# One weight plane moved from the first pass over the edges to the second

## The chip, the cores and the metric

The program runs on one core of one Trainium2 chip. The metric is the device time of one execution in microseconds (us). The kernel before was timed three times: the median is 6517.93 us, the lowest 6517.58, the highest 6518.69.

## What is computed

Four graph layers follow each other on 3125 nodes of 128 features and 100,000 edges that are sorted by destination. Each layer is behind a layer norm and is added to `x`. What matters here is that three of the layers see the edges only through matrices of source node by destination node:

```python
# layer 0: a softmax of beta * edge_weight over the edges of one source
ex  = exp(e - segment_max(e, src)[src]);  p = ex / segment_sum(ex, src)[src]
h   = segment_sum(norm_h[src] * p[:, None], dst)
# layer 1 (twice): attention, in which each edge counts once
out = segment_sum(alpha[:, :, None] * h[src], dst)
# layer 2 (three times): graph convolution with the edge weights
deg = segment_sum(edge_weight, dst);  norm = dinv[src] * edge_weight * dinv[dst]
agg = segment_sum(norm[:, None] * xl[src], dst) + b
```

Layer 3 gathers rows by relation and has no part in the change.

## The kernel before

**Planes.** The nodes are 25 tiles of 128. `ac_dram` holds, for each source tile, three planes of 128 sources by 3200 destinations: plane 0 the sum of the edge weights, plane 1 the count of edges, plane 2 the sum of the edges' shares (the exponentials of layer 0). A cell is a pair of a destination tile and a source tile; there are 625. The edges are sorted into chunks of 128 that belong to one cell each, 1408 chunks in all, with empty chunks in front.

**One chunk.** For 128 edges DVE makes one-hot matrices: `from_` has a one at each edge's source, `to` at its destination (`is_equal` of the constant row `m.iota` with a column of node numbers). A copy of `to` can be multiplied by a number per edge. PE then adds `from_`ᵀ·`to` to the cell's place in PSUM. Eight chunks are one turn, so there are 176 turns; sixteen turns are one block, and there are 11 blocks. `from_` and `to` are rings of three turns: DVE waits for `summed` before it writes the turn that is three ahead.

**The build, `source_tops` (from line 538).** POOL first sorts the edges with indirect DMAs into `cells_dram` (line 523, `sort_edges`) and counts what has landed. SP loads the rows of a block (line 600) when enough has landed (line 596), and afterwards moves the tables by which DVE and PE find the largest edge weight of each source (`look` on PE, `peak` on DVE, `tops_of` for a range of blocks: once ahead of the last block and once at the end). `mark` (line 670) makes one turn of `to` and `from_`, with node numbers that lie in PSUM (`tp`), and multiplies `to` by the weights. PE (line 786) sums 256 columns, weights beside counts. ACT moves two cells at a time: eviction to `stage` (line 737), clearing (line 746), and two stores from ACT's own queue (line 750), 128 rows of two planes each. PE has eight cells in PSUM and waits for `freed` before it starts on a cell whose place isn't cleared.

**Shares and the second pass.** `edge_shares` works out each edge's share and keeps it in `m.share_col`. `dense` (line 910) goes through the same chunks again: DVE makes `to` and `from_` (lines 973 and 974), now from node numbers in SBUF (`m.ends_col`), POOL multiplies `to` by the shares (line 927), PE sums 128 columns (line 1009), ACT evicts and clears (lines 957 and 962), and SP stores plane 2 (line 935). `l0_sum` reads plane 2 next. Plane 0 is first read in layer 2, plane 1 in layer 1. The order of the instructions on each engine is that of the code.

Of the kernel before, what the change touches and what calls it, by code (L numbers as in the profile page):

```python
# [8 lines left out]
ALU = mybir.AluOpType  # L9
# [92 lines left out]
def at(i, n=1):  # L102
    return bass.ds(i, n)
# [434 lines left out]
def source_tops(nc, m):  # L538
# [3 lines left out]
    with phase(nc) as (sb, ps, sem, block_):  # L542
# [14 lines left out]
        from_, to = sb("from", [P, RING, BB, P]), sb("to", [P, RING, BB, 2, P])  # L557
        stage, fresh, zeros_b = sb("stage", [P, STAGES, 2, 2, P]), sb("fresh", [P, 4, 2, P]), sb("zeros_b", [P, 512], BF16)
# [56 lines left out]
        def _(dve):  # L615
            v = nc.vector
            step = Chain(dve, d_)
            v.memset(fresh[:, :, :, :], 0.0).then_inc(cleared, 1)
            v.memset(zeros_b[:, :], 0.0).then_inc(cleared, 1)
            dve.wait_ge(cleared, 2)  # L620
            v.tensor_copy(fresh[:, 2, 1, :], m.ident[:, :])
            dve.wait_ge(zeroed, 1)
            v.tensor_copy(total[:, P:2 * P], m.ident[:, :]).then_inc(cleared, 1)
# [46 lines left out]
            def mark(n):  # L670

                b, cols = n % RING, slice(n % (P // BB) * BB, n % (P // BB) * BB + BB)
                if n >= RING:
                    dve.wait_ge(summed, (n - RING + 1) * BB)
                v.tensor_tensor(to[:, b, :, 1, :], mid(m.iota[:, :], BB), bc(tp[:, 1, cols], P), ALU.is_equal).then_inc(marked, 1)
                v.tensor_tensor(from_[:, b, :, :], mid(m.iota[:, :], BB), bc(tp[:, 0, cols], P), ALU.is_equal).then_inc(marked, 1)
                dve.wait_ge(marked, 3 * n + 1)
                v.tensor_tensor(to[:, b, :, 0, :], to[:, b, :, 1, :], bc(tp[:, 2, cols], P), ALU.mult).then_inc(marked, 1)  # L678
# [42 lines left out]
        def _(act):  # L721
# [6 lines left out]
            for i, cs in enumerate(HALVES):  # L728
# [6 lines left out]
                if i >= STAGES:  # L735
                    act.wait_ge(stored[slot], 32 * (i // STAGES))
                nc.scalar.activation(stage[:, slot, 0:n, :, :].rearrange("p c k d -> p (c k d)"), total[:, spot * FULL:(spot + n) * FULL],  # L737
                                     ACT.Copy).then_inc(evicted, 1)
# [4 lines left out]
                if q < NCELLS:  # L743
                    on = [(q + k) // NT == (q + k) % NT for k in range(2)]
                    one = 1 if on[1] else 2 if on[0] else 0
                    nc.scalar.activation(total[:, spot * FULL:(spot + 2) * FULL], fresh[:, one:one + 2, :, :].rearrange("p c k d -> p (c k d)"),
                                         ACT.Copy).then_inc(freed, 2)
                for k, c in enumerate(cs):
                    d, t = c // NT, c % NT
                    act.dma_start(m.ac_dram[t][:, 0:2, d * P:(d + 1) * P], stage[:, slot, k, :, :]).then_inc(stored[slot], 16)  # L750
# [4 lines left out]
        def _(pe):  # L755
# [19 lines left out]
            def sum_turn(n):  # L775

                for k in range(n * BB // G, (n + 1) * BB // G):
                    word, need = ahead
                    if k * G % BB == 0:
                        pe.wait_ge(marked, 3 * (n + 1))  # L780
                    pe.wait_ge(freed, need)
                    pe.nop(nofuse=True)
                    for c in range(G):
                        u = (k * G + c) % BB
                        spot = pe.snap(((word >> (3 * c)) & (SPOTS - 1)) * FULL, min_val=0, max_val=(SPOTS - 1) * FULL)
                        nc.tensor.matmul(total[:, at(spot, FULL)], from_[:, n % RING, u, :],  # L786
                                         to[:, n % RING, u, :, :].rearrange("p k d -> p (k d)"), start=False, stop=False, skip_group_check=True).then_inc(summed, 1)
# [17 lines left out]
            def turn_block(n):  # L805

                pe.wait_ge(rows_in[n % 2], 16 * (n // 2 + 1))
                pe.wait_ge(copied, 2 * n)
                pe.wait_ge(marked, 3 * TURN * n)
# [100 lines left out]
def dense(nc, m):  # L910

    with phase(nc) as (sb, ps, sem, block_):
        from_, to = sb("from", [P, RING, BB, P]), sb("to", [P, RING, BB, 2, P])
        stage = sb("stage", [P, STAGES, 2, P])
        zeros, zeros_b, zeroed = sb("zeros", [P, 2, P]), sb("zeros_b", [P, 512], BF16), sem("zeroed")
# [7 lines left out]
        def _(pool):  # L923
            for n in range(TURNS):
                b, cols = n % RING, slice(n * BB, (n + 1) * BB)
                pool.wait_ge(marked, 2 * n + 1)
                nc.gpsimd.tensor_tensor(to[:, b, :, 1, :], to[:, b, :, 0, :], bc(m.share_col[:, cols], P), ALU.mult).then_inc(weighed, 1)  # L927

        @block.sync
        def _(sp):  # L930
            for i, cs in enumerate(HALVES):
                sp.wait_ge(evicted, i + 1)
                for c in cs:
                    d, t = c // NT, c % NT
                    sp.dma_start(m.ac_dram[t][:, 2, d * P:(d + 1) * P], stage[:, i % STAGES, c % 2, :]).then_inc(stored[i % STAGES], 16)
# [4 lines left out]
        def _(act):  # L940
# [7 lines left out]
            for i, cs in enumerate(HALVES):  # L948
# [35 lines left out]
        def _(pe):  # L984
# [1064 lines left out]
```

## Time and profile before

| | us |
|---|---|
| median of the timed runs | 6517.93 |
| the profiled execution | 6503.04 |
| its span | 6501.7 |
| PE busy in it | 4801.9 |
| DVE busy | 4218.8 |
| POOL busy | 2059.2 |
| ACT busy | 1688.3 |

The mean granted clock of PE over the span is 0.79 of 2.4 GHz. Busy shares are means over stages: in some of them DVE is the engine that the others wait for, in some PE, and at the end of the span POOL gathers rows alone. What a change in one stage is worth has to be read in that stage. PE's busy time counts the passes' modelled ends, so it isn't the time in which the array computes.

### The profile page before, as it was taken

The numbers are of one execution on the slowest core, as the hardware profiler recorded it, in microseconds if no ns is written. First come the engines' busy times: TensorE is split into PE (matmuls) and PEld (weight loads), VectorE is DVE, ScalarE is ACT, GpSimd is POOL, SyncE is SP. The second block draws the span as 40 slices with busy tenths as digits, with TensorE's granted clock in tenths as the row PEclk, the third lists the DMA queues.
The fourth block names the chain that finished last, engine by engine and source line by source line (L and its number), as shares of the span: only waits on it lengthen the run. The fifth ranks groups of instructions, "written<-read, shape, count | busy, mean of one in ns | idle before, by whom it ended". The sixth has DMA issues, their size and how long they took to land. (4 is left out here: it accounts for less than half of the span.)

```text
span 6501.7 us, 67517 instructions
## 1 busy us (share of the span) xinstructions
PE 4801.9 (74%) x18820; PEld 2990.0 (46%) x18820; DVE 4218.8 (65%) x4727; ACT 1688.3 (26%) x2460; POOL 2059.2 (32%) x1810
## 2 busy tenths in 40 slices
PE   3788886455777788998888797888878877444443
PEld 1355553233666654984333397333334433333333
DVE  6799986767655556898999899899970020111112
ACT  0100344440013532444555400445530003000000
POOL 1677777300666630000000000000000002777776
PEclk7599997785898888558999955999989988555555
DMA  3011444337002354552333365333336656122222
GB/s 60 14 20 40 102 118 117 97 112 285 1 25 62 103 199 162 162 162 95 111 112 114 121 184 155 99 110 114 114 122 255 252 195 181 52 53 53 53 53 56
DMA packets 634283, 730.34 MB, mean 112 GB/s; under 512 B 106364, under 2 KB 566426, under 8 KB 614728
## 3 DMA queue, kind: packets, MB, share of 16 engines
q1 hardware_dynamic: 411814, 588.06, 28.8%
q10 hardware_dynamic: 170000, 81.96, 4.4%
q0 software_dynamic: 52144, 56.00, 3.6%
q8 instruction: 203, 3.33, 0.2%
q14 instruction: 122, 0.99, 0.1%
HBM read 542.42 MB, written 183.38 MB: 112 GB/s over the span
## 5 line engine op out<-in xcount | busy, mean ns | idle before, releaser
L1211 POOL DMA_INDIRECT ring<-rel_dram,rel_pair x806 | 765.9, 950 | 3357.6 <-POOLq L68 3112.4
L786 PE MATMUL total<-to,from 128*128 128x256 f32 x2816 | 778.6, 417 | 247.5 <-DVE to L678 142.0
L1814 PE MATMUL sums<-acc,hw 128*64 128x392 f32 x2144 | 746.5, 504 | 137.9 <-DVE acc L1748 137.5
L1291 PE MATMUL total<-ring,onehot 128*128 128x128 f32 x1612 | 416.1, 439 | 583.6 <-DMA ring<-rel_dram,rel_pair 583.0
L523 POOL DMA_INDIRECT cells_dram<-rec,place x742 | 715.6, 964 | 226.0 <-issue 216.3
L786 PEld LDWEIGHTS total<-to,from 128*128 128x128 f32 x2816 | 522.1, 200 | 509.7 <-issue 450.7
L1009 PE MATMUL total<-to,from 128*128 128x128 f32 x2816 | 603.8, 352 | 160.1 <-issue 145.2
L1246 DVE TENSOR_SCALAR onehot<-iota,loc_pair 128x128 f32<-128x128 f32 x806 | 180.0, 287 | 815.0 <-PE total L1291 815.0
L927 POOL TENSOR_TENSOR to<-to,acc 128x1024 f32<-128x1024 f32 x176 | 494.7, 2811 | 658.7 <-DVE to L973 658.7
L1291 PEld LDWEIGHTS total<-ring,onehot 128*128 128x128 f32 x1612 | 357.8, 325 | 641.8 <-issue 641.7
L1009 PEld LDWEIGHTS total<-to,from 128*128 128x128 f32 x2816 | 472.4, 223 | 292.2 <-issue 264.5
L1814 PEld LDWEIGHTS sums<-acc,hw 128*64 128x64 f32 x2144 | 269.5, 138 | 580.9 <-issue 306.8
L973 DVE TENSOR_TENSOR to<-iota,acc 128x1024 f32<-128x1024 f32 x176 | 236.4, 1343 | 321.1 <-PE total L1009 317.2
L1814 PE MATMUL sums<-p,hw 128*64 128x392 f32 x1056 | 375.8, 499 | 61.4 <-DVE p L1748 61.3
L1672 ACT ACTIVATE acc<-acc,a_src 128x1568 f32<-128x1568 f32 x200 | 320.5, 1602 | 352.1 <-DVE acc L1709 352.1
L1672 ACT ACTIVATE h<-h,a_src 128x1568 f32<-128x1568 f32 x200 | 320.4, 1602 | 351.9 <-DVE h L1709 351.9
L1879 PE MATMUL total<-strip,xl 128*128 128x512 f32 (+1 forms) x1050 | 403.6, 547 | 1.6 <-ACT xl L1886 1.6
L1709 DVE SCALAR_TENSOR_TENSOR h<-steep,a_src,flat 128x1568 f32<-128x1568 f32 x200 | 366.8, 1834 | 41.7 <-ACT steep L1639 41.7
L737 ACT ACTIVATE stage<-total 128x512 f32<-128x512 f32 x313 | 186.7, 597 | 793.2 <-PE total L786 746.3
L1561 DVE CUSTOM_DVE_ANT_0 acc<-row,mask 128x3136 f32<-128x3136 f32 x100 | 342.3, 3423 | 67.5 <-ACT mask L1491 59.1
L1709 DVE SCALAR_TENSOR_TENSOR acc<-steep,a_src,flat 128x1568 f32<-128x1568 f32 x200 | 366.6, 1833 | 0.0
L1561 DVE CUSTOM_DVE_ANT_0 dump<-row,mask 128x3136 f32<-128x3136 f32 x100 | 342.2, 3422 | 6.2 <-ACT mask L1491 4.1
(360 smaller groups left out, 6528.6 us busy)
## 6 DMA issues: line engine op xcount, KB each, us to landing
strip<-ac_dram SPq DMA_DIRECT2D x100, 1600.0 KB, 6.4
count<-ac_dram SPq DMA_DIRECT2D x200, 784.0 KB, 4.2
ac_dram<-stage ACTq DMA_DIRECT2D x625, 128.0 KB
lo_row<-lo_dram SPq DMA_DIRECT2D x44, 1024.0 KB, 6.7
h<-ac_dram SPq DMA_DIRECT2D x26, 1600.0 KB, 8.3
ac_dram<-stage SPq DMA_DIRECT2D x625, 64.0 KB, 1.6
acc<-ac_dram SPq DMA_DIRECT2D x24, 1600.0 KB, 8.3
rel_dram<-rows SPq DMA_DIRECT2D x25, 1024.0 KB, 5.4
```

The lines of the kernel that those rows point to most:

```text
L523: pool.indirect_dma_start(m.cells_dram[:, :], bass.IndirectOffsetOnAxis(ap=m.place[:, j:j + 1], axis=0), m.rec[:, j, :], None).then_inc(mo ...
L786: nc.tensor.matmul(total[:, at(spot, FULL)], from_[:, n % RING, u, :], to[:, n % RING, u, :, :].rearrange("p k d -> p (k d)"), start=False ...
L927: nc.gpsimd.tensor_tensor(to[:, b, :, 1, :], to[:, b, :, 0, :], bc(m.share_col[:, cols], P), ALU.mult).then_inc(weighed, 1)
L973: v.tensor_tensor(to[:, b, :, 0, :], mid(m.iota[:, :], BB), bc(m.ends_col[:, 1, cols], P), ALU.is_equal).then_inc(marked, 1)
L1009: nc.tensor.matmul(spots[:, at(spot), 0:P].rearrange("p o n -> p (o n)"), from_[:, n % RING, u, :], to[:, n % RING, u, 1, :], start=False, ...
L1211: pool.indirect_dma_start(ring[:, j % SLOTS, :], None, m.rel_dram[:, :], bass.IndirectOffsetOnAxis(ap=m.rel_pair[:, j:j + 1], axis=0)).the ...
L1291: last = nc.tensor.matmul(total[:, at(col, D)], onehot[:, j % U, :], ring[:, j % SLOTS, :], start=False, stop=False, skip_group_check=True)
L1561: v.tensor_tensor_reduce(dump[i % 2][:, 0:2 * HALF], row[:, k, 0:2 * HALF], mask[T % MASKS][:, 0:2 * HALF], 1.0, -BIG, ALU.add, ALU.max, t ...
L1672: nc.scalar.activation(z[n % 4], z[n % 4], ACT.Exp, bias=a_src[:, 1, t, k:k + 1]).then_inc(exped, 1)
L1709: v.scalar_tensor_tensor(z[n % 4], steep[:, i % 2, kk, :], a_src[:, 0, t, k:k + 1], flat[:, i % 2, kk, :], ALU.add, ALU.max).then_inc(peak ...
L1814: last = nc.tensor.matmul(psum[kk * 2 * HC:(kk + 1) * 2 * HC, banks(i) + q, 0:PIECE], hw[:, t, k, :], p[n % 3][:, piece], start=t == 0, st ...
L1879: last = nc.tensor.matmul(total[:, cols], xl[:, t, :], into[:, cols], start=t == 0, stop=t == NT - 1)
```

## The change

The multiplication by the edge weights, and with it plane 0, leaves the build and goes to `dense`. The build then sums 128 columns, counts alone, and stores plane 1. In `dense`, `to` has three parts: part 2 is the one-hot matrix, part 1 its product with the shares (POOL), part 0 its product with the weights, a new operation on DVE that reads `m.w_col`. PE sums 256 columns there, and SP stores planes 0 and 2 together. The rings, the number of turns and the slots of `stage` stay.

```diff
@@ source_tops
-        from_, to = sb("from", [P, RING, BB, P]), sb("to", [P, RING, BB, 2, P])
+        from_, to = sb("from", [P, RING, BB, P]), sb("to", [P, RING, BB, P])
...
-                v.tensor_tensor(to[:, b, :, 1, :], mid(m.iota[:, :], BB), bc(tp[:, 1, cols], P), ALU.is_equal).then_inc(marked, 1)
+                v.tensor_tensor(to[:, b, :, :], mid(m.iota[:, :], BB), bc(tp[:, 1, cols], P), ALU.is_equal).then_inc(marked, 1)
                 v.tensor_tensor(from_[:, b, :, :], mid(m.iota[:, :], BB), bc(tp[:, 0, cols], P), ALU.is_equal).then_inc(marked, 1)
-                dve.wait_ge(marked, 3 * n + 1)
-                v.tensor_tensor(to[:, b, :, 0, :], to[:, b, :, 1, :], bc(tp[:, 2, cols], P), ALU.mult).then_inc(marked, 1)
...
-                nc.scalar.activation(stage[:, slot, 0:n, :, :].rearrange("p c k d -> p (c k d)"), total[:, spot * FULL:(spot + n) * FULL],
-                                     ACT.Copy).then_inc(evicted, 1)
+                nc.scalar.activation(stage[:, slot, 0:n, :], spots[:, spot:spot + n, 0:P], ACT.Copy).then_inc(evicted, 1)
...
-                    act.dma_start(m.ac_dram[t][:, 0:2, d * P:(d + 1) * P], stage[:, slot, k, :, :]).then_inc(stored[slot], 16)
+                    act.dma_start(m.ac_dram[t][:, 1, d * P:(d + 1) * P], stage[:, slot, k, :]).then_inc(stored[slot], 16)
...
-                        pe.wait_ge(marked, 3 * (n + 1))
+                        pe.wait_ge(marked, 2 * (n + 1))
...
-                        nc.tensor.matmul(total[:, at(spot, FULL)], from_[:, n % RING, u, :],
-                                         to[:, n % RING, u, :, :].rearrange("p k d -> p (k d)"), start=False, stop=False, skip_group_check=True).then_inc(summed, 1)
+                        nc.tensor.matmul(total[:, at(spot, P)], from_[:, n % RING, u, :], to[:, n % RING, u, :],
+                                         start=False, stop=False, skip_group_check=True).then_inc(summed, 1)
@@ dense
-                pool.wait_ge(marked, 2 * n + 1)
-                nc.gpsimd.tensor_tensor(to[:, b, :, 1, :], to[:, b, :, 0, :], bc(m.share_col[:, cols], P), ALU.mult).then_inc(weighed, 1)
+                pool.wait_ge(marked, 3 * n + 1)
+                nc.gpsimd.tensor_tensor(to[:, b, :, 1, :], to[:, b, :, 2, :], bc(m.share_col[:, cols], P), ALU.mult).then_inc(weighed, 1)
...
-                    sp.dma_start(m.ac_dram[t][:, 2, d * P:(d + 1) * P], stage[:, i % STAGES, c % 2, :]).then_inc(stored[i % STAGES], 16)
+                    sp.dma_start(m.ac_dram[t][:, 0:PLANES:2, d * P:(d + 1) * P], stage[:, i % STAGES, c % 2, :, :]).then_inc(stored[i % STAGES], 16)
...
-                nc.scalar.activation(stage[:, i % STAGES, 0:n, :], spots[:, spot:spot + n, 0:P], ACT.Copy).then_inc(evicted, 1)
+                nc.scalar.activation(stage[:, i % STAGES, 0:n, :, :].rearrange("p c k d -> p c (k d)"), spots[:, spot:spot + n, 0:2 * P], ACT.Copy).then_inc(evicted, 1)
...
-                    nc.scalar.activation(spots[:, spot:spot + 2, 0:P], zeros[:, :, :], ACT.Copy).then_inc(freed, 2)
+                    nc.scalar.activation(spots[:, spot:spot + 2, 0:2 * P], zeros[:, :, :], ACT.Copy).then_inc(freed, 2)
...
-                v.tensor_tensor(to[:, b, :, 0, :], mid(m.iota[:, :], BB), bc(m.ends_col[:, 1, cols], P), ALU.is_equal).then_inc(marked, 1)
+                v.tensor_tensor(to[:, b, :, 2, :], mid(m.iota[:, :], BB), bc(m.ends_col[:, 1, cols], P), ALU.is_equal).then_inc(marked, 1)
                 v.tensor_tensor(from_[:, b, :, :], mid(m.iota[:, :], BB), bc(m.ends_col[:, 0, cols], P), ALU.is_equal).then_inc(marked, 1)
+                dve.wait_ge(marked, 3 * n + 1)
+                v.tensor_tensor(to[:, b, :, 0, :], to[:, b, :, 2, :], bc(m.w_col[:, cols], P), ALU.mult).then_inc(marked, 1)
...
-                    nc.tensor.matmul(spots[:, at(spot), 0:P].rearrange("p o n -> p (o n)"), from_[:, n % RING, u, :], to[:, n % RING, u, 1, :],
-                                     start=False, stop=False, skip_group_check=True).then_inc(summed, 1)
+                    nc.tensor.matmul(spots[:, at(spot), 0:2 * P].rearrange("p o n -> p (o n)"), from_[:, n % RING, u, :],
+                                     to[:, n % RING, u, 0:2, :].rearrange("p k d -> p (k d)"), start=False, stop=False, skip_group_check=True).then_inc(summed, 1)
```

On DVE in the build, where block 0's first turn follows the preparation of its rows (`tp` is the PSUM tile with the node numbers and weights), the kernel before has three operations a turn:

```order
L668 COPY acc<-tp 128x128
L675 TENSOR_TENSOR to<-iota,tp 128x8x128
L676 TENSOR_TENSOR from<-iota,tp 128x1024
L678 TENSOR_TENSOR to<-to,tp 128x8x128 [waits marked_1653]
L675 TENSOR_TENSOR to<-iota,tp 128x8x128
```

and the changed kernel two:

```order
L668 COPY acc<-tp 128x128
L675 TENSOR_TENSOR to<-iota,tp 128x1024
L676 TENSOR_TENSOR from<-iota,tp 128x1024
L675 TENSOR_TENSOR to<-iota,tp 128x1024
L676 TENSOR_TENSOR from<-iota,tp 128x1024
```

The multiply by the weights is gone there.

On DVE in `dense`, from its start (`acc` holds the columns of node numbers, weights and shares), the kernel before alternates two marks, and from the fourth turn on the first of them waits for PE (`summed`):

```order
L977 MEMSET zeros_b 128x256
L973 TENSOR_TENSOR to<-iota,acc 128x8x128 [waits zeroed_33396]
L974 TENSOR_TENSOR from<-iota,acc 128x1024
L973 TENSOR_TENSOR to<-iota,acc 128x8x128
L974 TENSOR_TENSOR from<-iota,acc 128x1024
L973 TENSOR_TENSOR to<-iota,acc 128x8x128
L974 TENSOR_TENSOR from<-iota,acc 128x1024
L973 TENSOR_TENSOR to<-iota,acc 128x8x128 [waits summed_33401]
```

The changed kernel has a third operation between the marks of one turn and those of the next:

```order
L975 MEMSET zeros_b 128x256
L969 TENSOR_TENSOR to<-iota,acc 128x8x128 [waits zeroed_33044]
L970 TENSOR_TENSOR from<-iota,acc 128x1024
L972 TENSOR_TENSOR to<-to,acc 128x8x128 [waits marked_33048]
L969 TENSOR_TENSOR to<-iota,acc 128x8x128
L970 TENSOR_TENSOR from<-iota,acc 128x1024
L972 TENSOR_TENSOR to<-to,acc 128x8x128 [waits marked_33048]
```

The first mark of a turn, which POOL waits for, now stands behind the multiply of the turn before.

On ACT in the build, one pair of cells before:

```order
L737 ACTIVATE stage<-total 128x512
L724 TENSOR_LOAD ends_row
L724 ISA x2
L746 ACTIVATE total<-fresh 128x512
L750 DMA ac_dram<-stage 128x2x128 x2
```

and in the changed kernel:

```order
L735 ACTIVATE stage<-total 128x256
L722 TENSOR_LOAD ends_row
L722 ISA x2
L743 ACTIVATE total<-fresh 128x2x128
L746 DMA ac_dram<-stage 128x128 x2
```

The order is the same; the activations have half the columns and each store one plane of two.

## Rows read from the trace of the kernel before

**Rows 1.** costliest groups (page): count | busy us, mean ns | idle
```profile
L786 PE MATMUL total<-to,from 128*128 128x256 f32 x2816 | 778.6, 417 | 247.5 <-DVE to L678 142.0
```

**Rows 2.** waits of SP's queue, 261 to 1240: total us, times, longest
```profile
SPq L596 <- POOLq L521: 76.3, 3, 36.5
```

**Rows 3.** time line of SP, 855 to 1120: start, us, what
```profile
979.86 0.35 SPq L600 DMA_DIRECT2D rows<-cells_dram  x1
...
1108.25 0.35 SPq L600 DMA_DIRECT2D rows<-cells_dram  x1
```

**Rows 4.** stretches: us, busy PE PEld DVE ACT POOL, clock, DMA, rate
```profile
600.00:700.00 100.00, 89.30 (x346) 57.08 (x345) 95.00 (x114) 23.98 (x40) 75.92 (x80) 0.97 0.32 72
...
1108.00:1240.00 132.00, 89.12 (x283) 50.08 (x284) 86.49 (x107) 70.72 (x118) 72.68 (x76) 0.85 0.51 131
...
1310.00:1432.00 122.00, 85.90 (x288) 50.00 (x288) 72.27 (x78) 75.30 (x126) 0.00 (x0) 0.93 0.51 148
...
2200.00:2370.00 170.00, 133.77 (x600) 107.01 (x600) 83.35 (x71) 107.54 (x294) 100.27 (x36) 0.80 0.41 117
```

**Rows 5.** time line of ACT, 1320 to 1330 us
```profile
1321.88 0.60 ACT L737 ACTIVATE stage<-total 128x512 f32<-128x512 f32 x1 [0.41 <-PE total L786]
1322.58 0.60 ACT L746 ACTIVATE total<-fresh 128x512 f32<-128x512 f32 x1
1322.59 0.89 ACTq L750 DMA_DIRECT2D ac_dram<-stage  x2
1323.58 0.60 ACT L737 ACTIVATE stage<-total 128x512 f32<-128x512 f32 x1 [0.41 <-issue]
```

**Rows 6.** line L737, blocks 9 and 10: ns min/median/max, first, last start
```profile
L737 ACT ACTIVATE stage<-total x59: 597/597/600, 1125.1 to 1235.9; 128x512 f32<-128x512 f32 x59
...
L737 ACT ACTIVATE stage<-total x65: 384/597/599, 1313.8 to 1430.2; 128x512 f32<-128x512 f32 x64, 128x256 f32<-128x256 f32 x1
```

**Rows 7.** line L973 over the whole span
```profile
L973 DVE TENSOR_TENSOR to<-iota,acc x176: 1224/1226/2917, 1602.1 to 2352.8; 128x1024 f32<-128x1024 f32 x176
```

**Rows 8.** time line of DVE, 2000 to 2010 us
```profile
2004.02 1.23 DVE L973 TENSOR_TENSOR to<-iota,acc 128x1024 f32<-128x1024 f32 x1 [1.70 <-PE total L1009]
...
2008.24 1.23 DVE L973 TENSOR_TENSOR to<-iota,acc 128x1024 f32<-128x1024 f32 x1 [1.86 <-PE total L1009]
```

**Rows 9.** time line of DVE, 1603 to 1618 us
```profile
1603.24 1.22 DVE L974 TENSOR_TENSOR from<-iota,acc 128x1024 f32<-128x1024 f32 x1
1604.38 2.92 DVE L973 TENSOR_TENSOR to<-iota,acc 128x1024 f32<-128x1024 f32 x1
1607.22 1.21 DVE L974 TENSOR_TENSOR from<-iota,acc 128x1024 f32<-128x1024 f32 x1
1608.35 2.91 DVE L973 TENSOR_TENSOR to<-iota,acc 128x1024 f32<-128x1024 f32 x1
```

**Rows 10.** time line of POOL, 1603 to 1618 us
```profile
1603.41 2.80 POOL L927 TENSOR_TENSOR to<-to,acc 128x1024 f32<-128x1024 f32 x1 [399.86 <-DVE to L973]
1607.37 2.81 POOL L927 TENSOR_TENSOR to<-to,acc 128x1024 f32<-128x1024 f32 x1 [1.16 <-DVE to L973]
```

**Rows 11.** time line of DVE, 285 to 300 us
```profile
285.72 1.21 DVE L676 TENSOR_TENSOR from<-iota,tp 128x1024 f32<-128x1024 f32 x1
286.85 1.21 DVE L678 TENSOR_TENSOR to<-to,tp 128x1024 f32<-128x1024 f32 x1
```

**Rows 12.** lines L962 (whole span) and L957 (from 2200 us)
```profile
L962 ACT ACTIVATE total<-zeros x309: 387/388/390, 1812.3 to 2363.6; 128x256 f32<-128x256 f32 x155
...
L957 ACT ACTIVATE stage<-total x149: 271/384/385, 2199.7 to 2366.0; 128x256 f32<-128x256 f32 x148, 128x128 f32<-128x128 f32 x1
```

**Rows 13.** the stores' issues, lines L750 and L935, over the whole span
```profile
L750 ACTq DMA_DIRECT2D ac_dram<-stage x625: 366/491/2959, 533.5 to 1430.7; - x157
...
L935 SPq DMA_DIRECT2D ac_dram<-stage x625: 319/432/1792, 1812.1 to 2367.6; - x157
```

**Rows 14.** time line of PE, 600 to 612 us
```profile
599.64 4.37 PE L786 MATMUL total<-to,from 128*128 128x256 f32 x16
```

More of the change, by code:

```diff
@@ L556, in source_tops @@
         gap_i, gap, first, blank = sb("gap_i", [KB, 1], I32), sb("gap", [KB, 1]), sb("first", [KB, 1]), sb("blank", [KB, 1])
-        from_, to = sb("from", [P, RING, BB, P]), sb("to", [P, RING, BB, 2, P])
-        stage, fresh, zeros_b = sb("stage", [P, STAGES, 2, 2, P]), sb("fresh", [P, 4, 2, P]), sb("zeros_b", [P, 512], BF16)
+        from_, to = sb("from", [P, RING, BB, P]), sb("to", [P, RING, BB, P])
+        stage, fresh, zeros_b = sb("stage", [P, STAGES, 2, P]), sb("fresh", [P, 4, P]), sb("zeros_b", [P, 512], BF16)
         total = ps("total", [P, 4 * 512])
@@ L617, in _ @@
             step = Chain(dve, d_)
-            v.memset(fresh[:, :, :, :], 0.0).then_inc(cleared, 1)
+            v.memset(fresh[:, :, :], 0.0).then_inc(cleared, 1)
             v.memset(zeros_b[:, :], 0.0).then_inc(cleared, 1)
             dve.wait_ge(cleared, 2)
-            v.tensor_copy(fresh[:, 2, 1, :], m.ident[:, :])
+            v.tensor_copy(fresh[:, 2, :], m.ident[:, :])
             dve.wait_ge(zeroed, 1)
-            v.tensor_copy(total[:, P:2 * P], m.ident[:, :]).then_inc(cleared, 1)
+            v.tensor_copy(total[:, 0:P], m.ident[:, :]).then_inc(cleared, 1)
             v.sem_inc(freed, SPOTS)
@@ L745, in _ @@
                     one = 1 if on[1] else 2 if on[0] else 0
-                    nc.scalar.activation(total[:, spot * FULL:(spot + 2) * FULL], fresh[:, one:one + 2, :, :].rearrange("p c k d -> p (c k d)"),
-                                         ACT.Copy).then_inc(freed, 2)
+                    nc.scalar.activation(spots[:, spot:spot + 2, 0:P], fresh[:, one:one + 2, :], ACT.Copy).then_inc(freed, 2)
                 for k, c in enumerate(cs):
                     d, t = c // NT, c % NT
-                    act.dma_start(m.ac_dram[t][:, 0:2, d * P:(d + 1) * P], stage[:, slot, k, :, :]).then_inc(stored[slot], 16)
+                    act.dma_start(m.ac_dram[t][:, 1, d * P:(d + 1) * P], stage[:, slot, k, :]).then_inc(stored[slot], 16)
             for k in range(STAGES):
@@ L808, in turn_block @@
                 pe.wait_ge(copied, 2 * n)
-                pe.wait_ge(marked, 3 * TURN * n)
+                pe.wait_ge(marked, 2 * TURN * n)
                 for c in range(3):
@@ L912, in dense @@
     with phase(nc) as (sb, ps, sem, block_):
-        from_, to = sb("from", [P, RING, BB, P]), sb("to", [P, RING, BB, 2, P])
-        stage = sb("stage", [P, STAGES, 2, P])
-        zeros, zeros_b, zeroed = sb("zeros", [P, 2, P]), sb("zeros_b", [P, 512], BF16), sem("zeroed")
+        from_, to = sb("from", [P, RING, BB, P]), sb("to", [P, RING, BB, 3, P])
+        stage = sb("stage", [P, STAGES, 2, 2, P])
+        zeros, zeros_b, zeroed = sb("zeros", [P, 2, 2 * P]), sb("zeros_b", [P, 512], BF16), sem("zeroed")
         total = ps("total", [P, 8 * 512])
@@ L1001, in _ @@
                 if k * G % BB == 0:
-                    pe.wait_ge(marked, 2 * (n + 1))
+                    pe.wait_ge(marked, 3 * (n + 1))
                     pe.wait_ge(weighed, n + 1)
```

## The prediction

> **What bounds the kernel now.** I read the page first for the two passes over the edges, then the engine table by stretches, then what the SP queue waits for, then the time lines of ACT, DVE and POOL inside each pass. The reader is to see that the two halves of the change fall into stretches with different limits.
>
> The build, `source_tops`, runs beside POOL's scatter of the edges. Its matrix line is L786, with 2816 passes, two for every chunk of 128 edges [rows 1]; that of the second pass, `dense`, is L1009. A block of 16 turns may start only when its rows are in `cells_dram`, so when the scatter has passed it. SP waited for exactly that three times, 76.3 us in all [rows 2], and its loads of the rows of block 8 and block 9 stand at 979.86 and 1108.25 us [rows 3]; blocks count from 0 and the last is 10. What blocks 0 to 7 gain is waited away before block 8, and what block 8 gains before block 9. Only from 1108 us on does a faster build move the end. There, in blocks 9 and 10, PE is busy 89.1 of 132 us and 85.9 of 122 us, DVE 86.5 and 72.3 [rows 4], and neither is the limit. ACT's time line is: eviction (L737) at 1321.88, clearing (L746) at 1322.58, two stores issued by ACT's own queue from 1322.59 for 0.89 us, the next eviction at 1323.58 [rows 5]. The loop takes 1.70 us a pair of cells, ACT's engine works 1.2 of it, and the rest is the queue, which issues the stores one after the other before it can look at the next pair. Blocks 9 and 10 have 59 and 65 evictions, from 1125.1 to 1235.9 and 1313.8 to 1430.2 us [rows 6]: 110.8 and 116.4 us, where 58 and 64 gaps of 1.70 would be 98.6 and 108.8. The rest are hiccups.
>
> In `dense`, 176 turns of 8 chunks, the first mark of the first turn starts at 1602.1 and that of the last at 2352.8 us [rows 7], so a turn takes 750.7/175 = 4.29 us. In the middle of it DVE waits for PE 1.70 and 1.86 us a turn [rows 8]. So PE's pace counts there, and DVE seems to have room for one more operation of 1.2 us. The start of the stage says otherwise. Before PE holds DVE up, the same mark (L973) takes 2.92 and 2.91 us instead of 1.23, and its partner (L974) starts at 1603.24 and 1607.22 [rows 9]; from long mark to long mark it is 3.97 us (1604.38 to 1608.35). POOL's multiply starts at 1603.41 and 1607.37, takes 2.80 and 2.81 us, and ends at 1606.21 and 1610.18 [rows 10]; the long marks end 1.09 and 1.08 us behind that, about one mark's own length. So DVE's marks and POOL's multiply don't run beside each other. Mark, mark, and a part of POOL's span that is its own follow in turn: two marks at the 1.14 us from start to start (1603.24 to 1604.38) leave 3.97 - 2.28 = 1.69 us for POOL. The rest of its 2.81 us is waiting for the second mark.
>
> **What the change removes.** (1) In the build, 176 multiplies L678, 1.13 us from start to start [rows 11]. In blocks 0 to 8 that is hidden by the scatter. Without that cover, 144 turns at 1.13 us would be 163 us at most, less what PE then holds back. In blocks 9 and 10 one a block is on the path, the first turn, since later marks run ahead of ACT: 2 x 1.13 = -2.3 us. (2) The evictions and clearings halve from 512 to 256 columns, 0.60 to about 0.39 us, as L962 and L957 of `dense` show [rows 12]. The loop is set by the queue behind the eviction, so I cost this at zero; if the clearing's 0.21 us did reach the path, it would be -26 us over 124 pairs. (3) The stores become one plane instead of two. A store of one plane takes SP's queue 0.319 us at least and 0.432 in the median to issue (L935), one of two planes takes ACT's 0.366 and 0.491 (L750) [rows 13]; the two stores of a pair are one of each (0.89 us with the gap) [rows 5]. That ACT issues one plane at SP's times is an estimate. A pair saves 0.047 + 0.059 = 0.106 us, and 59 + 65 pairs 13.2 us. (4) The hiccups are 12.2 + 7.6 = 19.8 us; the long issues that cause part of them (up to 2.96 us) should come half as often with half the packets, an estimate: I take -8, between 0 and -15. Sum of the build: -2.3 - 13.2 - 8 = -24 us, bounds -2 and -57. The tile maximum scans around block 10 and the share stage stay as they are.
>
> **What it adds to `dense`.** (5) One DVE multiply a turn, `to` by `w_col`, with both operands in SBUF like the marks. The trace of before has no such operation beside POOL. Below, it costs nothing: it fits DVE's 1.70 us of waiting. Above, it is one more link of the chain: 3.97 + 1.13 = 5.10 us a turn. I take the upper end, because L973 and L974 have the same form (two SBUF operands, 128 x 1024, 1.2 us alone) and stand in that chain. PE needs the multiply, POOL's product and both marks before a turn. Behind the multiply on DVE are queued the marks of the next turn, and POOL waits for the first of those.
> The Trainium skill, page "SBUF — State Buffer", section "Who interferes with whom", says that a VectorE instruction with two SBUF inputs contends with a GpSimd instruction that reads SBUF, that the lock is exclusive and that the later one blocks fully. By it the multiply is in the chain; by the bare durations (three DVE operations of 1.2 us under 4.29) it is free. The trace agrees with the rule for the marks: 2.92 us against 1.23. No run here shows it for the multiply.
> The last turn's mark then starts at 1602.1 + 175 x 5.10 = 2494.6, 141.8 us later than now. Behind it now lie 2366.0 - 2352.8 = 13.2 us to the last eviction [rows 7, 12], because DVE runs up to three turns ahead. Then PE stands right behind: 1.14 + 2.96 for mark and POOL (1607.22 to 1610.18), 1.2 for the multiply, 4.4 for PE and an estimated 0.5 to the eviction, 10.2 together. So +141.8 - 3.0 = +139 us.
> (6) PE's moving operand grows from 128 to 256 columns. In the build 16 such passes took 4.37 us [rows 14], with the clock granted at 0.97 in that stretch [rows 4], under 5.10, so hidden; without that cover 0.1 a turn, 18 us. (7) ACT's eviction and clearing become 0.60 each, so a pair takes 0.69 + 0.60 = 1.29 us at most (1321.88 to 1322.58, then 0.60). With one chunk a cell, 4 pairs a turn, that is 5.2 against DVE's 5.10; if ACT's instructions overlap as DVE's do (1.22 us long, 1.14 apart), it is a little less. The last 149 evictions now take 166 us [rows 12], 1.12 each. I add 5 us for jitter between two such equal rates, between 0 and 36: SP's long issues, up to 1.79 us [rows 13], may come twice as often with twice the packets. (8) SP issues two planes, 0.86 us a pair against 1.28, hidden; four slots of `stage` last 5 us. (9) The granted clock was 0.80 in the last stretch [rows 4]; at 5.1 us a turn PE has slack for such dips. Sum of `dense`: +139 + 5 = +144, bounds 0 (all of it hidden) and +175.
>
> **Sum.** The profiled execution took 6503.0 us (span 6501.7); +144 - 24 = +120 gives 6623. The median is 6517.9, 14.9 more than that execution, which I carry over: 6638 us.
>
> **The rivals.** (A) The multiply hides. For it speaks that DVE waits for PE in mid-stage; against it the 2.9 us marks. Then PE's 256 columns and ACT's 1.29 us a pair remain: 149 pairs at (1.29 - 1.12) = 25 us, and up to 0.1 us in each of some 130 earlier turns, 13 us. Net -24 + 38 = +14, 6532 us. (B) Not slower: as A, and the eviction too stays below PE's pace, since consecutive ACT instructions overlap. The place is `dense`'s last stretch; it decides in this direction if a pair costs ACT under 1.12 us and DVE's three operations stay under 4.29 us a turn. Then only the build's gain is left: 6494 us. Two ACT instructions of 0.60 us in a row already exceed 1.12. (C) The wider passes at the lower clock level become the bound: 16 passes of 4.37 us at 2.4 GHz are 8.7 us at 1.2 GHz. With half the time at each level a turn takes 5.83 us, over 100 turns 73 us more than the chain: 6711 us. Against it: in block 10 the granted clock was 0.93 with passes of this width at 85.9 us of 122 [rows 4].
>
> **How the numbers follow.** Forecast 0.84, A 0.06, B 0.04, C 0.06. A measurement of this kernel can't tell a change under about 0.2% (13 us) from none; A lies at that edge and is split between no change and slower. So faster 0.04, within 0.2% 0.03, slower 0.93. The range takes the build from -32 to -5 and `dense` from +120 to +175: 6605 to 6690; it leaves out A and B, and C's upper part.
>
> **What would show it.** In the changed profile's `dense`, DVE's first marks should be some 5.1 us apart through most of the stage, with one of the three DVE operations of each turn long (about 2.9 us) and PE waiting for DVE or POOL; the stage should end near 2486 us of the span, 24 earlier for the build and 144 later. The load of block 9's rows should stay near 1108 us; ACT's loop in blocks 9 and 10 should be 1.59 us. The forecast is wrong if DVE's idle in `dense` is still ended by PE, or if blocks 8 and 9 start earlier.

## The result and the profile after

The changed kernel is slower: its median is 6639.92 us (6634.26 to 6647.37, 4 runs), that of the kernel before in the same session 6517.76 (6511.65 to 6518.69), a ratio of 1.019 with a 95% interval of 1.0172 to 1.0208. The forecast was 6638 us. The profiled execution, 6647.37 us, is the slowest of its four; it lies 144.3 us above the profiled one of before, the medians 122.2. (DVE is VectorE, POOL is GpSimd, ACT is ScalarE, PE is TensorE, SP is SyncE; SBUF holds the operands, PSUM the sums of PE.)

| | before | after |
|---|---|---|
| `dense`, first mark to last eviction (starts) | 763.9 us | 907.2 us |
| one turn of `dense` | 4.29 us | 5.11 us |
| ACT's loop in block 10, a pair of cells | 1.70 us | 1.545 us |
| block 10, first to last eviction | 116.4 us | 104.8 us |

**`dense`.** The groups of DVE's first mark, of its multiply, of POOL's multiply and of ACT's late evictions, after (ns min/median/max, first and last start; [rows 7, 12] before):

```profile
L969 DVE TENSOR_TENSOR to<-iota,acc x176: 1210/1212/1226, 1596.2 to 2489.9; 128x1024 f32<-128x1024 f32 x176
L972 DVE TENSOR_TENSOR to<-to,acc x176: 2909/2912/2919, 1598.5 to 2492.1; 128x1024 f32<-128x1024 f32 x176
L923 POOL TENSOR_TENSOR to<-to,acc x176: 2802/2810/2813, 1597.6 to 2491.2; 128x1024 f32<-128x1024 f32 x176
...
L953 ACT ACTIVATE stage<-total x210: 378/587/601, 2202.0 to 2503.4; 128x512 f32<-128x512 f32 x105
```

The first mark moves on by (2489.9 - 1596.2)/175 = 5.107 us a turn. All 176 multiplies are long, the shortest 2.909 us; no mark is. The stage ends at 2503.4 us of the span, not near the forecast's 2486: in this execution it began only 5.9 us earlier than before. In the time lines of DVE and of POOL in mid-stage, after, DVE has no idle time:

```profile
2004.76 1.21 DVE L969 TENSOR_TENSOR to<-iota,acc 128x1024 f32<-128x1024 f32 x1
2005.89 1.21 DVE L970 TENSOR_TENSOR from<-iota,acc 128x1024 f32<-128x1024 f32 x1
2007.03 2.91 DVE L972 TENSOR_TENSOR to<-to,acc 128x1024 f32<-128x1024 f32 x1
2009.86 1.21 DVE L969 TENSOR_TENSOR to<-iota,acc 128x1024 f32<-128x1024 f32 x1
```

```profile
2006.05 2.81 POOL L923 TENSOR_TENSOR to<-to,acc 128x1024 f32<-128x1024 f32 x1 [2.30 <-DVE to L969]
2011.15 2.81 POOL L923 TENSOR_TENSOR to<-to,acc 128x1024 f32<-128x1024 f32 x1 [2.30 <-DVE to L969]
```

POOL ends at 2008.86, the multiply 1.08 us later at 2009.94: it did its own work only after POOL's. In [rows 8] DVE waited for PE here; now PE waits for the multiply, 99 times and 55.3 us in all.

**The build.** ACT in block 10, after, to be laid beside [rows 5]:

```profile
1321.39 0.38 ACT L735 ACTIVATE stage<-total 128x256 f32<-128x256 f32 x1 [0.54 <-issue]
1322.00 0.39 ACT L743 ACTIVATE total<-fresh 128x256 f32<-128x256 f32 x1 [0.23 <-ACT stage L735]
1322.02 0.81 ACTq L746 DMA_DIRECT2D ac_dram<-stage  x2
1322.93 0.38 ACT L735 ACTIVATE stage<-total 128x256 f32<-128x256 f32 x1 [0.54 <-issue]
```

From eviction to clearing it is 0.61 us (0.70 before), from there to the next eviction 0.93 (1.00 before). Evictions of block 10 (ns, first and last start), the stores' issues over the whole span ([rows 6, 13] before), and the waits of SP's queue for the scatter ([rows 2] before):

```profile
L735 ACT ACTIVATE stage<-total x65: 277/383/384, 1309.4 to 1414.2; 128x256 f32<-128x256 f32 x64, 128x128 f32<-128x128 f32 x1
...
L746 ACTq DMA_DIRECT2D ac_dram<-stage x625: 326/454/3327, 515.9 to 1414.5; - x157
...
SPq L596 <- POOLq L521: 159.8, 4, 47.8
```

SP's waiting doubled, from 76.3 to 159.8 us, and the rows of block 9 come at 1112.18 instead of 1108.25 us ([rows 3]), with the scatter itself 5.6 us later in this execution: what the earlier blocks gained is waited away. Block 9's evictions, before, after, and in the build alone of experiment 1 (its last ones lie behind the end of [rows 6], so it has 63 and not 59):

```profile
L737 ACT ACTIVATE stage<-total x63: 597/597/600, 1125.1 to 1246.4; 128x512 f32<-128x512 f32 x63
...
L735 ACT ACTIVATE stage<-total x63: 383/383/384, 1128.2 to 1242.8; 128x256 f32<-128x256 f32 x63
...
L735 ACT ACTIVATE stage<-total x63: 384/384/386, 1121.9 to 1232.5; 128x256 f32<-128x256 f32 x63
```

The stretches of [rows 4], after (us, busy PE, PEld, DVE, ACT, POOL, granted clock, DMA share, GB/s):

```profile
600.00:700.00 100.00, 84.91 (x398) 60.59 (x397) 83.32 (x105) 22.74 (x59) 75.90 (x80) 0.85 0.29 57
1111.00:1244.00 133.00, 95.30 (x302) 63.11 (x302) 74.97 (x99) 48.56 (x126) 74.92 (x78) 0.50 0.31 75
1300.00:1416.00 116.00, 90.17 (x287) 61.50 (x287) 60.19 (x77) 48.44 (x126) 0.00 (x0) 0.50 0.30 84
2202.00:2372.00 170.00, 141.16 (x533) 91.94 (x532) 170.00 (x100) 125.02 (x216) 93.64 (x34) 1.00 0.59 165
```

DVE is busy 170.00 of 170.00 us in the last of them, a stretch of `dense`. In blocks 9 and 10 the granted clock is 0.50, the lower level of 1.2 GHz, where it was 0.85 and 0.93; in the stretch of `dense` it is 1.00 instead of 0.80.

### The profile page after: what moved, and what is told of

Read it like the earlier page. It is cut to its first block and busy times, and to the rows that moved or that the text cites. A ratio compares the mean times of both kernels' runs of the same rounds, so it can differ in the third digit from the quotient of the medians.

```text
span 6646.0 us, 67517 instructions
## 1 busy us (share of the span) xinstructions
PE 4851.5 (73%) x18820; PEld 3005.8 (45%) x18820; DVE 4488.0 (68%) x4727; ACT 1685.1 (25%) x2460; POOL 2058.9 (31%) x1810
## 5 line engine op out<-in xcount | busy, mean ns | idle before, releaser
L1007 PE MATMUL total<-to,from 128*128 128x256 f32 x2816 | 750.7, 399 | 156.4 <-issue 89.2
L782 PE MATMUL total<-to,from 128*128 128x128 f32 x2816 | 647.4, 378 | 255.7 <-DVE from L676 138.5
L972 DVE TENSOR_TENSOR to<-to,acc 128x1024 f32<-128x1024 f32 x176 | 512.6, 2912 | 0.0
L1670 ACT ACTIVATE acc<-acc,a_src 128x1568 f32<-128x1568 f32 x200 | 320.5, 1603 | 352.2 <-DVE acc L1707 352.2
L690 DVE TENSOR_REDUCE top<-alike 128x4 f32<-128x512 f32 x352 | 239.1, 687 | 231.3 <-PE alike L798 230.8
```

The source lines that it names most:

```text
L782: nc.tensor.matmul(total[:, at(spot, P)], from_[:, n % RING, u, :], to[:, n % RING, u, :], start=False, stop=False, skip_group_check=True) ...
L972: v.tensor_tensor(to[:, b, :, 0, :], to[:, b, :, 2, :], bc(m.w_col[:, cols], P), ALU.mult).then_inc(marked, 1)
L1007: nc.tensor.matmul(spots[:, at(spot), 0:2 * P].rearrange("p o n -> p (o n)"), from_[:, n % RING, u, :], to[:, n % RING, u, 0:2, :].rearran ...
L1670: nc.scalar.activation(z[n % 4], z[n % 4], ACT.Exp, bias=a_src[:, 1, t, k:k + 1]).then_inc(exped, 1)
```

## The experiments

The theory: DVE instructions with two SBUF operands and POOL's multiply shut each other out, so the new multiply is a link of a serial chain. The rivals: PE's 256 columns, ACT's pair or the two-plane stores cost the time; or the multiply is slow by itself. Ratios are to the kernel before on the same chip, with 95% intervals; "`dense`" is first mark to last eviction, from starts in the profile.

| run | ratio | `dense` us |
|---|---|---|
| build alone | 0.9961 (0.9947 to 0.9975) | 760.0 |
| dense alone | 1.0222 (1.0205 to 1.0239) | 906.8 |
| no multiply on DVE | 1.0023 (1.0014 to 1.0033) | 795.4 |
| marks from PSUM | 1.0020 (1.0011 to 1.0030) | 794.6 |
| weights from PSUM | 1.0017 (1.0008 to 1.0027) | 794.9 |
| marks and weights from PSUM | 1.0017 (1.0008 to 1.0027) | 793.9 |
| no multiply on POOL (one run) | 6494.47 us beside 6499.2 | 783.1 |
| marks from PSUM, narrow clearing | 0.9991 (0.9982 to 1.0000) | 783.5 |
| build alone, one store a pair | 0.9926 (0.9911 to 0.9941) | 762.9 |
| marks and weights from PSUM, one store a pair | 0.9965 (0.9951 to 0.9979) | 795.2 |

**1. The build alone.** The changed `source_tops` with the old `dense`. Plane 0 isn't made, so its two readers take plane 1; beside the old `dense` the edit against the changed kernel is:

```diff
-    kind, into = (1, m.cnt) if first else (0, m.deg)
+    kind, into = (1, m.cnt) if first else (1, m.deg)
...
-                sp.dma_start(strip[:, t % STRIPS, :], m.ac_dram[t][:, 0, :]).then_inc(strip_in[t % STRIPS], 16)
+                sp.dma_start(strip[:, t % STRIPS, :], m.ac_dram[t][:, 1, :]).then_inc(strip_in[t % STRIPS], 16)
```

> The build of the changed kernel with the dense of the kernel before; the weight plane is left out, and the two places that read it read the count plane in its stead, which moves as many bytes. Theory (the build's gain is 15 to 21 us, and all of the loss is in dense): 6497 to 6503 us, edge_shares 124 us as before. Rival (the 9.5 us more that edge_shares took in the changed kernel's profile come from the build, for instance from the stores of its end): 6506 to 6512 us, with edge_shares at 133 us again.

6472.29 us beside 6497.04: -0.39%, that is -25 us (-16 to -34). The expected times started from a before of 6518 us, so the differences count: the theory's -15 to -21 lie inside the interval, the rival's -6 to -12 don't. From the first instruction of `edge_shares` to that of `dense` (some 6 us more than by the marks of the expectation) it took 138 us, nearly as in the changed kernel's profile (140; before 130). But it took 132 with the build of before and the new `dense`, and 126 with the new build and the marks from PSUM. So it varies by execution.

**2. `dense` alone.** The old build with the new `dense`; the weight plane is made twice.

```diff
+                dve.wait_ge(marked, 3 * n + 1)
+                v.tensor_tensor(to[:, b, :, 0, :], to[:, b, :, 2, :], bc(m.w_col[:, cols], P), ALU.mult).then_inc(marked, 1)
...
-                    sp.dma_start(m.ac_dram[t][:, 2, d * P:(d + 1) * P], stage[:, i % STAGES, c % 2, :]).then_inc(stored[i % STAGES], 16)
+                    sp.dma_start(m.ac_dram[t][:, 0:PLANES:2, d * P:(d + 1) * P], stage[:, i % STAGES, c % 2, :, :]).then_inc(stored[i % STAGES], 16)
...
```

> The build of before, three planes' work in all: it still makes the weight plane, and the changed dense makes and stores it again. Theory (the two halves of the change are independent, dense +143): 6661 us, one turn of dense 5.11 us. Rival (part of dense's loss is owed to what the build does ahead of it): under 6640.

6643.9 us, a ratio of 1.0222, +144 us; the stage 906.8 us. Against this chip's 6497 that is the theory's +143 us, and not the rival's, under +122. The two halves add: -0.39 + 2.22 = +1.83%, beside the 1.9 measured together.

**3. No multiply on DVE.** The weight plane is left zero.

```diff
-                dve.wait_ge(marked, 3 * n + 1)
-                v.tensor_tensor(to[:, b, :, 0, :], to[:, b, :, 2, :], bc(m.w_col[:, cols], P), ALU.mult).then_inc(marked, 1)
```

> The changed kernel without VectorE's multiply in dense; the weight plane is left zero, everything else (the 256 columns of PE, the two planes evicted and stored, the wide clearings) stays. Theory (the multiply is one more link of a chain in which VectorE's two-SBUF-operand instructions and POOL's multiply follow one another): without it the chain is 3.97 us a turn, under PE's pace, so VectorE waits for PE again and dense's first mark to last eviction takes 764 to 800 us instead of 907; the whole 6497 to 6533 us. Rival (the added 143 us are PE's wider passes, ACT's 1.2 us a pair or the two-plane stores): dense stays at 880 to 907 us, the whole 6610 to 6640.

`dense` falls from 907.2 to 795.4 us. So the multiply carries 112 of the 143 us. The other 31 (35 beside the build alone, 760.0) stay without it, and the whole is 0.23% above before. Both stretches below, one early in `dense` and one near its end, are of this run, then of the build alone, columns as above:

```profile
1800.00:1900.00 100.00, 93.22 (x376) 66.78 (x376) 54.37 (x47) 19.97 (x34) 65.99 (x24) 1.00 0.15 43
2230.00:2340.00 110.00, 93.26 (x346) 58.08 (x345) 50.56 (x43) 97.21 (x172) 61.74 (x22) 1.00 0.74 207
```

```profile
1800.00:1900.00 100.00, 77.72 (x375) 59.58 (x376) 54.85 (x46) 13.89 (x36) 65.88 (x24) 0.93 0.09 25
2230.00:2340.00 110.00, 86.19 (x406) 66.79 (x406) 56.75 (x48) 73.56 (x202) 67.85 (x25) 0.89 0.42 121
```

Early on PE makes 376 passes of 256 columns in 100 us, at a granted clock of 1.00, and 375 of 128, at 0.93: the wider passes cost no time. Near the end ACT is busy 97.21 of 110 us with 172 instructions, against 73.56 with 202. Two instructions are a pair of cells, so a pair takes 110/86 = 1.28 us instead of 110/101 = 1.09. ACT's evictions wait for PE only 1.1 us in this stretch, 14.9 in the build alone. There ACT's wider pair is the bound.

**4. No multiply on POOL.** The share plane is left zero.

```diff
-                nc.gpsimd.tensor_tensor(to[:, b, :, 1, :], to[:, b, :, 2, :], bc(m.share_col[:, cols], P), ALU.mult).then_inc(weighed, 1)
+            nc.gpsimd.memset(to[:, :, :, 1, :], 0.0).then_inc(weighed, 1)
...
-                    pe.wait_ge(weighed, n + 1)
```

> The changed kernel without POOL's multiply in dense; the share plane is left zero, all else stays, every VectorE operand in SBUF. Theory: with nothing to shut it out the multiply takes 1.2 us instead of 2.91, VectorE's three follow at 1.14 us, 3.4 a turn, and VectorE waits for PE; dense 795 us, the whole about 1.002 of the kernel before. Rival (the multiply is long by itself, for instance because it reads what the mark before it has just written): 2.9 us stays, and the turn is about 5.1 us.

The same DVE multiply, group by line:

```profile
L969 DVE TENSOR_TENSOR to<-to,acc x176: 1217/1219/1223, 1578.8 to 2346.9; 128x1024 f32<-128x1024 f32 x176
```

1.219 us instead of 2.912, so it isn't long by itself. `dense` came to 783.1 us, 12 below the expected 795; PE here waits for one engine less a turn, and whether that is the cause wasn't tried.

**5. Marks from PSUM.**

```diff
-        total = ps("total", [P, 8 * 512])
-        spots = total[:, :].rearrange("p (s n) -> p s n", n=512)
+        total = ps("total", [P, 4 * 512])
+        iota_p = ps("iota_p", [P, 512])
+        spots = total[:, :].rearrange("p (s n) -> p s n", n=FULL)
...
-                v.tensor_tensor(to[:, b, :, 2, :], mid(m.iota[:, :], BB), bc(m.ends_col[:, 1, cols], P), ALU.is_equal).then_inc(marked, 1)
-                v.tensor_tensor(from_[:, b, :, :], mid(m.iota[:, :], BB), bc(m.ends_col[:, 0, cols], P), ALU.is_equal).then_inc(marked, 1)
+                v.tensor_tensor(to[:, b, :, 2, :], mid(iota_p[:, 0:P], BB), bc(m.ends_col[:, 1, cols], P), ALU.is_equal).then_inc(marked, 1)
+                v.tensor_tensor(from_[:, b, :, :], mid(iota_p[:, 0:P], BB), bc(m.ends_col[:, 0, cols], P), ALU.is_equal).then_inc(marked, 1)
...
```

> The changed kernel; in dense the two marks read the row of column numbers from PSUM instead of SBUF (a copy laid there at the start), so that each has one SBUF operand only, and the sums lie two to a bank, as in the build. The multiply keeps both operands in SBUF. Theory (only VectorE instructions with two SBUF operands shut out POOL's multiply): marks stay at 1.2 us, POOL's multiply falls from 2.81 to about 1.7 us as the second mark no longer holds it, the multiply is the one instruction that still waits for POOL, about 0.5 us; VectorE's turn is 4.1 us, under PE's pace, and dense takes 764 to 800 us; the whole 6497 to 6533 us. Rival (any VectorE instruction and POOL's share SBUF, whatever their operands): turn stays 5.1 us, the whole 6640. Rival 2 (reading PSUM costs VectorE more than the lock): marks over 1.6 us, turn 4.5 to 5 us, 6560 to 6640.

DVE in mid-stage and POOL beside it:

```profile
1802.09 1.21 DVE L972 TENSOR_TENSOR from<-iota_p,acc 128x1024 f32<-128x1024 f32 x1
1803.22 2.01 DVE L974 TENSOR_TENSOR to<-to,acc 128x1024 f32<-128x1024 f32 x1
1805.15 1.22 DVE L971 TENSOR_TENSOR to<-iota_p,acc 128x1024 f32<-128x1024 f32 x1
```

```profile
1802.25 1.90 POOL L925 TENSOR_TENSOR to<-to,acc 128x1024 f32<-128x1024 f32 x1 [2.46 <-DVE to L971]
```

POOL's multiply now runs beside the second mark and takes 1.90 us (1.7 expected). DVE's multiply still waits for its end at 1804.15 and ends 1.08 us behind it. DVE's chain is 4.20 us (1802.09 to 1806.29), just under PE's pace.

**6. Weights from PSUM.** The weights are copied to PSUM once, and the sums lie two to a bank as in 5.

```diff
-                v.tensor_tensor(to[:, b, :, 0, :], to[:, b, :, 2, :], bc(m.w_col[:, cols], P), ALU.mult).then_inc(marked, 1)
+                v.tensor_tensor(to[:, b, :, 0, :], to[:, b, :, 2, :], bc(w_p[:, cols], P), ALU.mult).then_inc(marked, 1)
...
```

> The changed kernel; in dense the multiply alone reads its weights from PSUM, so it has one SBUF operand; the two marks keep both of theirs in SBUF. Theory (an instruction of VectorE is shut out by POOL's multiply, and shuts it out, only with two SBUF operands): the multiply falls from 2.91 to 1.2 us and runs beside POOL, the next turn's first mark becomes the long one instead; the chain is mark, mark, 1.69 us of POOL, 3.97 us a turn as in the kernel before, under PE's 4.27: dense 795 us and the whole 1.002 of the kernel before, no more than with the marks moved. Rival (it is the time that VectorE's three instructions and POOL's together take from the SBUF, whichever operand is where): the turn stays over 4.6 us, the whole 1.01 or more.

The group of the multiply, then DVE's first marks at the start of the stage:

```profile
L974 DVE TENSOR_TENSOR to<-to,w_p x176: 1206/1216/1218, 1581.7 to 2361.5; 128x1024 f32<-128x1024 f32 x176
```

```profile
1582.83 1.79 DVE L971 TENSOR_TENSOR to<-iota,acc 128x1024 f32<-128x1024 f32 x1
1586.80 1.78 DVE L971 TENSOR_TENSOR to<-iota,acc 128x1024 f32<-128x1024 f32 x1
1590.77 1.78 DVE L971 TENSOR_TENSOR to<-iota,acc 128x1024 f32<-128x1024 f32 x1
```

With one operand in PSUM the multiply runs beside POOL at 1.216 us. The next turn's first mark is the long one again, at 1.78 us, and the turn is 3.97 us (1582.83 to 1586.80), the chain of the kernel before. Moving one small operand takes off 112 us of `dense`.

**7. Marks and weights from PSUM.** The edits of 5 and 6 together.

> As the run with the marks from PSUM, and the multiply reads its weights from PSUM too, so no VectorE instruction of dense has two SBUF operands. Theory (two SBUF operands are what shuts POOL out): the multiply falls from 2.01 to 1.2 us, POOL's from 1.90 to about 1.7, VectorE's turn is 3.4 us and VectorE waits for PE again from the start; the whole does not move, 6500 to 6515 us on this chip where that run took 6509, since PE's 4.27 us a turn and ACT's 1.26 us a pair set the end. Rival (VectorE's turn of 4.20 us in that run still held dense up): 10 to 15 us less, about 6497.

1.0017, no different from 5 or 6: DVE waits for PE from the start (169.9 us in all), and a faster DVE is worth nothing more. POOL's multiply stays at 1.90 us, where 1.7 was expected.

**8. Narrow clearing.** The edit of 5 in the changed kernel, and the weight plane's sums are not cleared between cells.

```diff
-                    nc.scalar.activation(spots[:, spot:spot + 2, 0:2 * P], zeros[:, :, :], ACT.Copy).then_inc(freed, 2)
+                    nc.scalar.activation(spots[:, spot:spot + 2, P:2 * P], zeros[:, :, 0:P], ACT.Copy).then_inc(freed, 2)
```

> As the run with the marks from PSUM, but the clearing covers the share plane alone, 256 columns a pair instead of 512; the weight plane is not cleared between cells and so holds sums that run on. Theory (the 31 to 36 us that dense keeps when VectorE's chain is gone are ACT's pace at the end, 1.26 us a pair against 1.04 to 1.1): the pair falls to 1.05 us, dense from 795 to 764 to 772 us, the whole to 6475 to 6490. Rival (they are the two-plane stores, 204 GB/s at the end against 116 to 129, or PE's wider passes): dense stays at 790 to 795, the whole 6505 to 6512.

Only a part came: `dense` 794.6 to 783.5 us, the ratio from 1.0020 to 0.9991 (19 us). ACT near the end:

```profile
2294.32 0.60 ACT L955 ACTIVATE stage<-total 128x512 f32<-128x512 f32 x1
2295.01 0.39 ACT L960 ACTIVATE total<-zeros 128x256 f32<-128x256 f32 x1
2295.42 0.60 ACT L955 ACTIVATE stage<-total 128x512 f32<-128x512 f32 x1
2296.11 0.39 ACT L960 ACTIVATE total<-zeros 128x256 f32<-128x256 f32 x1
2297.25 0.60 ACT L955 ACTIVATE stage<-total 128x512 f32<-128x512 f32 x1 [0.76 <-DMA ac_dram<-stage]
```

Undisturbed, a pair is 1.10 us, but waits for PE and, here, for a store stand between. ACT's width is a part of the 35 us; how the rest divides between its eviction and the stores wasn't taken apart. DVE's chain of 4.20 us may also have cut the gain short, as DVE is busy 98.03 of 110 us from 2230 to 2340; narrow clearing with the weights in PSUM wasn't run.

**9. One store a pair in the build.** The build alone, with one DMA for two cells of one destination tile (300 of 313 evictions); the others keep one a cell.

```diff
...
-                    act.dma_start(m.ac_dram[t][:, 1, d * P:(d + 1) * P], stage[:, slot, k, :]).then_inc(stored[slot], 16)
+                    act.dma_start(m.ac_dram[t:t + 2, :, 1, d * P:(d + 1) * P].rearrange("t p d -> p t d"), stage[:, slot, 0:2, :]).then_inc(stored[slot], 16)
...
```

> As the run of the build alone (6472 us, counts read in place of weights), and a pair of cells that lie in one column of tiles is stored with one DMA instead of two. Theory (ACT's loop in blocks 9 and 10 is set by its queue, which issues the stores one after the other, 1.54 us a pair): one issue of 0.45 us less, loop 1.15 to 1.2 us, over 124 pairs -42 us: 6425 to 6440, and long issues about half as many. Rival (behind ACT's queue stands PE, or VectorE's looks, at nearly the same pace): -5 to -20 us, 6452 to 6467.

0.9926 against 0.9961: 23 us, nearer the rival's 20 than the theory's 42. ACT in block 10, and the group of block 10's evictions:

```profile
1321.63 0.38 ACT L740 ACTIVATE stage<-total 128x256 f32<-128x256 f32 x1
1322.24 0.39 ACT L748 ACTIVATE total<-fresh 128x256 f32<-128x256 f32 x1 [0.23 <-ACT stage L740]
1322.26 0.37 ACTq L751 DMA_DIRECT2D ac_dram<-stage  x1
1322.76 0.38 ACT L740 ACTIVATE stage<-total 128x256 f32<-128x256 f32 x1
...
1324.46 0.38 ACT L740 ACTIVATE stage<-total 128x256 f32<-128x256 f32 x1 [0.69 <-PE total L791]
```

```profile
L740 ACT ACTIVATE stage<-total x65: 278/383/385, 1281.0 to 1373.4; 128x256 f32<-128x256 f32 x64, 128x128 f32<-128x128 f32 x1
```

ACT's own loop is 1.13 us, as expected, but block 10 still takes 92.4 us (103.9 with two stores), where 64 such loops would be 72. In it ACT's evictions wait for PE 30 times, 24.7 us in all (21 times and 15.2 us with two stores). Below are that wait (total us, times, longest), from 1282 to 1373 us, and the stretch around it, columns as above; block 10 begins at 1281 us:

```profile
ACT stage L740 <- PE total L791: 24.7, 30, 1.4
...
1270.00:1372.00 102.00, 81.22 (x277) 59.23 (x278) 57.98 (x73) 47.78 (x124) 0.00 (x0) 0.50 0.31 92
```

So PE stands behind ACT's queue, as the rival has it, at a granted clock of 0.50. What holds PE itself there wasn't tried.

**10. Both repairs.** The edits of 7 and 9 in the changed kernel; the whole computation.

> The whole computation: the changed kernel with dense's VectorE operands in PSUM and one store a pair in the build. If the gains add: the build's -25 and -42 us, dense's +36: 6460 to 6475 us, a ratio of 0.995 to the kernel before, so both kernels are beaten. If the store's gain is cut short by PE: 6485 to 6505, no difference from before.

6478.56 us, 0.9965: the kernel before is beaten by 23 us (14 to 32), and by the two ratios (0.9965 and 1.019) the changed kernel by 2.2%. Beside run 7 (1.0017) the single store is worth 34 us here, 23 in 9 and 42 expected; the intervals don't tell these apart.

## Why the forecast came out, and where its steps did not

**The chain, step 5: right, and its cause shown.** Forecast 5.10 us a turn, measured 5.107. Three runs tell the mechanism from its rivals: without POOL's multiply DVE's takes 1.219 us, with an operand in PSUM 1.216, and with the operands as they were 2.912. So the multiply isn't slow by itself, and the total of SBUF traffic doesn't set the turn; what counts is two SBUF operands on DVE while POOL works. By the rule of the Trainium skill, page "SBUF — State Buffer", section "Who interferes with whom", which the forecast set beside [rows 9], the multiply had to be a link of the chain; these runs agree with it, operand by operand.

**The end of `dense`: two terms off, against each other.** Behind the last mark the forecast put 10.2 us, with PE right behind DVE; it is 2503.4 - 2489.9 = 13.5, as PE was still on earlier passes when the last multiply ended. The 5 us for jitter between ACT and DVE did not show in the turns. 893.7 + 13.5 = 907.2, forecast 892.5 + 10.2 + 5 = 907.7.

**Step 6, PE's wider passes: free**, and more so than thought: in the early stretch of experiment 3 they cost nothing even uncovered, where the forecast had 18 us. **Rival A** had the right size for the wrong reason in part: 38 us, of which 13 were PE's; measured 35 us in the profiles and 36 by the ratios (1.0017 - 0.9961), with no slowing of PE early on. Its net, +14 us, is what the runs with the multiply out of the chain show: 1.0017, +11. Rival B's condition, an ACT pair under 1.12 us, did not hold (1.28 in experiment 3), nor did rival C's: in the late stretch of `dense` the granted clock was 1.00.

**The build: the sum right (-24, measured -25), its terms not.** The loop became 0.155 us shorter, -20 us over the 126 gaps of blocks 9 and 10. Step 2 cost the shorter eviction at nothing; by the pairs shown it lets the clearing and the stores start 0.09 us earlier, some -11 us of these. Step 3's issues gave 0.07 us a pair, -9 instead of -13. Step 4 is the step that failed: the hiccups hardly shrank with the packets. With all 63 evictions of block 9 they are, before, 121.3 - 62 x 1.70 = 15.9 us there and 7.6 in block 10 (the forecast's 12.2 came from 59). After, they are 114.6 - 62 x 1.545 = 18.8 and 104.8 - 64 x 1.545 = 5.9, and in the build alone 14.8 and 5.0. So -8 was forecast, +1 and -4 measured. In the build alone -19.5 for the loop, -3.7 for the hiccups and -2.0 ahead of the blocks' first evictions (step 1, -2.3 forecast) make up the -25. Issues above 0.9 us number 39 of 625 before, 40 after and 37 in the build alone, with half as much to move in each. With half as many issues they number 6 of 325 (experiment 9) and 10 of 325 (experiment 10). They go with the number of issues rather than with what is moved; what makes one long stays open.

That the sum came out is luck in part, as step 2's missing -11 made up for what steps 3 and 4 fell short. Nor did the forecast foresee the clock in the build (step 9 is on `dense`). It fell to 0.50 in blocks 9 and 10: in block 10 a pass of 128 columns took 458 ns, one of 256 before 431, so PE gained nothing from half the columns.

**The total.** 6638 forecast, 6639.92 measured, with terms that were off by up to 11 us and cancelled; so close a hit is luck, the size of `dense`'s loss is not. That the profiled execution is 7 us above its median is of that execution: `edge_shares` took 9 us longer and the scatter began 5.6 us later, neither of which the other runs tie to the change.

## What to carry to other kernels

Before an instruction is put into an engine's idle time, look at the stretch in which the other engines don't hold it up: there, neighbours that take longer than alone show whether it will run beside them. Where DVE and POOL work side by side, count DVE's SBUF operands: one of two in PSUM, even a small one, took the operation out of the chain. Work that leaves a stage pays only up to the next bound, so follow the gain there by stretches.

## What the runs showed of the hardware that was not expected

- POOL's multiply of 128x1024 takes 1.90 us beside DVE marks with one SBUF operand (experiment 5); beside a mark with two it shows as 2.81 us. The 1.69 us taken for it from start times was only what sticks out behind the mark.
- Halving the columns of a pass saved PE no time in two places. In block 10 the granted clock was 0.50 with 128 columns and 0.93 with 256, with 458 and 431 ns a pass. In the early stretch of `dense` it was 0.93 with 128 (build alone) and 1.00 with 256 (experiment 3), with 375 and 376 passes in 100 us. Why the clock differs wasn't tried.
- Two stores of one cell each hold ACT's queue for 0.81 us, one DMA for both cells 0.37, and the long issues fell from 37 of 625 to 6 of 325: what is moved matters less there than how often.
